# Routed slots 2 to 7 of a mixture of experts, taken in twos on TensorE

### What is the reference?

```python
route_prob = softmax(xt @ Ws + bs); p = max(route_prob); routes = argmax(route_prob)
h = gelu(einsum('td,edf->tef', xt, W1) + b1)          # 192 -> 768, all experts
out = einsum('tef,efd->ted', h, W2) + b2               # 768 -> 192
final = where(routes == 0, common, p * sel + (1 - p) * common)
```

### Which lines change?

For slots 2 to 7, `hidden` is cut into `hidden_high` (128-row part) and `hidden_low` (64-row part), and TensorE's order becomes, for two slots at once: both high parts, both low parts, the turns of the next two slots, down(j-1), down(j). Slots 0 and 1 keep the order they had. VectorE's order follows: both `gathered`, then two `result`. `hT` has three buffers in place of two, and ScalarE's wait for a free one goes by three.

```diff
-        hT = view(2, FF)
+        hT = view(3, FF)
...
-                if j >= 2:
-                    act.wait_ge(down_ready, TILES + j - 1)
+                if j >= 3:
+                    act.wait_ge(down_ready, TILES + j - 2)
...
-            for j in range(NR):
+            gathered(2)
+            gathered(3)
+            result(0)
+            for j in range(2, NR, 2):
                 if j + 2 < NR:
                     gathered(j + 2)
+                    gathered(j + 3)
+                result(j - 1)
                 result(j)
+            result(NR - 1)
...
-            def hidden(j):
+            def hidden_high(j):
...
+
+            def hidden_low(j):
+
+                e = expert(j)
                 for f in range(FC):
...
-            for j in range(NR):
-                hidden(j)
+            for j in range(2):
+                hidden_high(j)
+                hidden_low(j)
+                turn_rows(j + 2)
+            down(0)
+            for j in range(2, NR, 2):
+                hidden_high(j)
+                hidden_high(j + 1)
+                hidden_low(j)
+                hidden_low(j + 1)
                 if j + 2 < NR:
                     turn_rows(j + 2)
-                if j:
-                    down(j - 1)
+                    turn_rows(j + 3)
+                down(j - 1)
+                down(j)
             down(NR - 1)
```

More of the change, by code:

```diff
@@ L695, in hidden @@
                 act.wait_ge(hidden_ready, j + 1)
-                if j >= 2:
-                    act.wait_ge(down_ready, TILES + j - 1)
+                if j >= 3:
+                    act.wait_ge(down_ready, TILES + j - 2)
                 for f in range(FC):
-                    last = act.activation(hT[:, j % 2, f * P:(f + 1) * P], ps[:, l1_bank(j, f), l1_cols(f)], ACT.Gelu,
+                    last = act.activation(hT[:, j % 3, f * P:(f + 1) * P], ps[:, l1_bank(j, f), l1_cols(f)], ACT.Gelu,
                                           bias=bias[:, f:f + 1])
@@ L1416, in down @@
                 for f in range(FC):
-                    last = mm(ps[:, 4 + j % 2, 0:D], hT[:, j % 2, f * P:(f + 1) * P], w2[:, expert(j), f],
+                    last = mm(ps[:, 4 + j % 2, 0:D], hT[:, j % 3, f * P:(f + 1) * P], w2[:, expert(j), f],
                               start=(f == 0), stop=(f == FC - 1))
@@ L1495, in _ @@
                     pe.wait_ge(overflow_loaded, 64 * (o + 1))
-                    hidden(NR + o)
+                    hidden_high(NR + o)
+                    hidden_low(NR + o)
                     down(NR + o)
```

### Where does the old version spend its time?

One profiled execution on the slowest core, in us unless ns is written; L12 is line 12 of the kernel. 1 busy time (PEld: TensorE's weight loads), 2 busy tenths in 40 slices (PEclk: granted clock), 3 DMA queues, 4 the chain that ended last, 5 costly groups with the idle time before them and its releaser, 6 DMA issues.

```text
span 126.6 us, 2483 instructions
## 1 busy us (share of the span) xinstructions
PE 116.8 (92%) x902; PEld 93.3 (74%) x902; DVE 66.1 (52%) x226; ACT 51.3 (40%) x134; POOL 39.9 (32%) x66
## 2 busy tenths in 40 slices
PE   5997899999999999998889999999999999999930
PEld 2324555977877876997667559998999999999930
DVE  1289991642798974969651867358033123201130
ACT  4144433621558999233212673005522541551300
POOL 7200000220494910001420008781754462333150
PEclk9999999999999999999999999999999999999995
DMA  3999999999999999996003002485742201100010
GB/s 66 375 396 400 348 338 294 261 327 311 316 310 300 317 291 273 294 290 180 1 15 114 0 0 53 119 77 132 165 87 42 51 17 31 47 8 0 4 45 10
DMA packets 13287, 21.23 MB, mean 168 GB/s; under 512 B 1752, under 2 KB 9290, under 8 KB 13274
## 3 DMA queue, kind: packets, MB, share of 16 engines
q1 hardware_dynamic: 11978, 18.95, 49.2%
q0 software_dynamic: 1152, 1.93, 8.5%
q10 hardware_dynamic: 144, 0.17, 0.9%
HBM read 19.51 MB, written 1.97 MB: 170 GB/s over the span
## 4 chain that ended last, share of the span: by engine, by line
PE 81%; DVE 8%; DMA 4%; issue 2%; POOL 1%; SPq 1%; ACT 0%; POOLq 0%
PE ps L1417 13%; PE ps L1404 8%; PE ps L1152 7%; PE ps L1387 6%; PE ps L1216 6%; PE ps L1408 5%; DVE arena L766 5%; PE ps L1368 5%; DMA arena<-wtok_dram 4%; PE ps L1234 4%; PE ps L1103 4%; PE ps L1376 3%; PE ps L1288 2%; PE ps L1273 2%; PE ps L1316 2%; PE ps L1202 2%
## 5 line engine op out<-in xcount | busy, mean ns | idle before, releaser
L699 ACT ACTIVATE arena<-ps,b 128x128 f32<-128x128 f32 x48 | 13.3, 375 | 27.9 <-PE ps L1408 27.9
L452 POOL TENSOR_TENSOR rstd<-var,minus_half 128x2 f32<-128x2 f32 x8 | 5.6, 699 | 45.0 <-DVE var L788 23.5
L1417 PE MATMUL ps<-w,arena 128*128 128x192 f32 x96 | 17.0, 328 | 0.0
L1072 DVE SCALAR_TENSOR_TENSOR arena<-ps,arena 128x192 f32<-128x192 f32 x8 | 3.3, 418 | 25.3 <-PE ps L1417 21.5
L1417 PEld LDWEIGHTS ps<-w,arena 128*128 128x128 f32 x96 | 15.4, 190 | 0.2
L1152 PE MATMUL ps<-arena 128*128 128x193 f32 (+1 forms) x64 | 13.1, 342 | 1.3 <-DVE arena L766 1.3
L1152 PEld LDWEIGHTS ps<-arena 128*128 128x128 f32 (+1 forms) x64 | 10.2, 189 | 5.3 <-DVE arena L766 3.8
L766 DVE SCALAR_TENSOR_TENSOR arena<-arena,vec 128x192 f32<-128x192 f32 (+1 forms) x31 | 12.5, 418 | 1.7 <-ACT arena L565 0.9
L512 POOL DMA_INDIRECT out<-arena,tok_w x8 | 8.0, 1005 | 16.7 <-DVE arena L1072 16.7
L497 POOL DMA_INDIRECT arena<-expert_rows,tok_u x8 | 7.9, 984 | 13.2 <-DVE tok_u L999 11.1
L1404 PE MATMUL ps<-xr,w1a 128*128 128x128 f32 x96 | 12.0, 275 | 0.0
(11 more groups left out here) (183 smaller groups left out, 184.7 us busy)
## 6 DMA issues: line engine op xcount, KB each, us to landing
w<-w_dram SPq DMA_DIRECT2D x9, 576.0 KB, 12.7
w1a<-w1a_dram SPq DMA_DIRECT2D x9, 384.0 KB, 11.0
arena<-wtok_dram SPq DMA_DIRECT2D x7, 480.0 KB, 7.1
w1b<-w1b_dram SPq DMA_DIRECT2D x18, 96.0 KB, 11.4
arena<-xT_dram SPq DMA_DIRECT2D x6, 256.0 KB, 8.8
win<-win_dram SPq DMA_DIRECT2D x1, 676.5 KB, 11.6
token_base<-h SPq DMA_DIRECT2D x4, 96.5 KB, 3.2
expert_rows<-u SPq DMA_DIRECT2D x1, 384.0 KB, 2.6
```

What stands on the lines that cost most here:

```text
L699: last = act.activation(hT[:, j % 2, f * P:(f + 1) * P], ps[:, l1_bank(j, f), l1_cols(f)], ACT.Gelu, bias=bias[:, f:f + 1])
L1417: last = mm(ps[:, 4 + j % 2, 0:D], hT[:, j % 2, f * P:(f + 1) * P], w2[:, expert(j), f], start=(f == 0), stop=(f == FC - 1))
```

### What were the times without the change?

| what | value |
|---|---|
| measured, median of 3 | 128.33 us |
| profiled execution, its own time | 128.47 us |
| its span | 126.6 us |
| TensorE (PE) busy | 116.8 us, 92% |
| VectorE (DVE) busy | 66.1 us, 52% |
| ScalarE (ACT) busy | 51.3 us, 40% |
| GpSimd (POOL) busy | 39.9 us, 32% |
| PE's share of the chain that ended last | 81% |
| granted TensorE clock, mean | 0.987 of full speed |

### What happened to the run time?

Run time went down by 0.68%.

| what | before | after |
|---|---|---|
| first comparison, median of 4 runs each | 128.32 us | 127.63 us |
| ratio, with 95% interval | | 0.9932 [0.9917, 0.9947] |
| second comparison, later, median | 128.65 us (11 runs) | 127.49 us (6 runs) |
| ratio, with 95% interval | | 0.9911 [0.9893, 0.9929] |
| span of the first profiled execution | 126.6 us | 125.8 us |

The kernel became faster, by 0.7 us in the first comparison and by 1.16 us in the second. Two rows of the table say little about the change. Of the 2.3 us by which PE busy fell, 1.6 us lie in the first 84 us (79.50 against 77.90 us busy), ahead of slot 2. The granted clock was 1.00 in both traces from 91.6 to 119.3 us, its upper level of 2.4 GHz, and its means differ only behind 123 us, where TensorE has no matmul left (0.54 against 0.66).

The account below looks back on a forecast made before the run. TensorE was taken to bound the kernel where the change acts. Per pair 0.13, 0.17 and 0.05 us, together about 0.35 us, three times 1.05 us saved, gave 127.3 us, range 126.8 to 127.9.

Parts of the forecast that it names:

- TensorE bounds this part: Slots 2 to 7: TensorE fills each 4.53 us slot period without waits, while ScalarE needs about 1.7 us of it.
- What a step costs: Going from 128-row to 64-row matmuls and back costs about 0.35 us, saved once for each of three pairs of slots.
- the step from the high to the low part: High part: takes 1.43 us against 1.30 for twelve instructions at down's scaled pace, so about 0.13 us goes here.
- the end of the low part: Behind the low part's last matmul: the next turn starts only at 93.93 us, about 0.17 us late.
- the first turn: Turn behind the low part: holds 0.16 us against 0.11 for the second, 0.05 us more.
- The rival of a slow low part: Low part: 0.0725 us an instruction is simply its pace; gain near 0.5 us, time about 127.8 us.
- No new waits: Between low(j) and down(j) TensorE has over 3 us of work against 1.7 of Gelu; third buffer keeps ScalarE from waiting.
- The way to slower: Each pair: a late gathered base or free buffer holds TensorE some 0.3 us, no gain, about 129.2 us; slower with 0.04.

### Why was the prediction right, and which of its terms were off?

The forecast was 127.3 us, 1.05 us faster than the 128.33 us of the kernel before, in a range of 126.8 to 127.9. Measured were 127.63 us in the first comparison (ratio 0.9932 [0.9917, 0.9947]) and 127.49 in a second, later one (0.9911 [0.9893, 0.9929]).

**The main cause.** TensorE loses time here each time that it goes from matmuls over 128 rows to matmuls over 64 rows and back, and the change halves the number of those steps in slots 2 to 7, from six to three. In the trace the stretch from slot 2's high part to the end of the last down fell from 28.76 to 27.67 us, 1.09 us, which is 0.36 us for each step removed. With the two parts back in slot order, and all else of the change kept, the kernel took 128.81 us against 128.61 for the kernel before, so the gain was gone. With the two parts in twos, but turns and downs one by one and two Gelu buffers as before, it took 127.49 against 128.61. Both of these runs kept the new order of VectorE, which so gives nothing by itself. With six steps more than in slot order it took 131.12 us, and its stretch was 2.36 us longer, 0.39 us a step.

**TensorE bounds this part: right.** From slot 2 to the last down no matmul or weight load is listed as waiting for another engine, before or after. The time saved on TensorE came out one for one: the kernel before and a second trace of the changed kernel both start the stretch at 91.63 us, and there the whole span fell from 126.6 to 125.5 us.

**What a step costs: the sum right, its terms a little off.** The forecast put 0.13 us on the step from the high to the low part, 0.17 us on the end of the low part and 0.05 us on the first turn. The trace of the changed kernel gives 0.09, 0.20 and 0.05. The high part was given too fast a pace, 0.109 us an instruction, scaled from down's columns; twelve more of them take 1.34 us, 0.112 each. The rest, 1.43 - 1.34 = 0.09, is the step. The two errors, 0.04 us too much and 0.03 too little, nearly cancel, so it is in part luck that 1.05 us came so near the stretch's 1.09. The forecast also counted a turn in all three pairs, but the last has none: there down's first matmuls pay, and that pair gained 0.40 us.

**The rival of a slow low part: ruled out.** The forecast left open that the low part's 0.0725 us an instruction is simply its pace, which would have left a gain near 0.5 us. Twelve more low instructions in a row cost 0.67 us, 0.056 each; what is over in a low part of 0.87 us, 0.20, is the step back.

**What the step is.** When the low part of slots 2 to 7 was run over all 128 rows (which computes something else), with the same buffers, order and waits, every part took 1.34 us and the first weight load of a part behind another started 0.11 us ahead of its matmul. At a change of rows the load starts together with its matmul (both at 93.03 us for a low part on 64 rows). The Trainium skill, in "TensorEngine Tiling (Array Packing)", section "Key Properties", states that changing the tiling mode, and not just the tile, drains TensorE. The traces agree: inside the low part the matmuls change from tile to tile at 0.056 us an instruction, half of the 0.112 over 128 rows, and the changes of mode cost 0.09 us going down and 0.25 to 0.30 coming back. How much of that is the emptying of the array and how much the weight load that no longer runs ahead stays open.

**No new waits: right, and the third buffer is why in one place.** With two buffers for the Gelu rows and turns and downs one by one, the Gelu of slots 3, 5 and 7 waited 1.39, 1.39 and 1.21 us for a down to free its buffer, and the last down stood idle for 0.15 us. The other downs did not wait. So the third buffer is worth about 0.12 us here, and taking turns and downs in twos nothing that the rows show. The way to slower that the forecast named, results in twos that come late and hold TensorE for 0.3 us in each pair, did not appear.

**The two comparisons.** The first gave 0.69 us and the second 1.16, and their intervals overlap; the forecast, 1.05 us, lies between. In the first, the profiled execution of the changed kernel began the stretch 0.34 us late, since a first load of weights took 5.77 us to land instead of 5.39, ahead of all changed code. But that execution was the slowest of four (127.38 to 127.72 us), and of the 0.47 us between the two gains 0.33 lie in the kernel before, which took 128.32 and then 128.65 us. What moved it is not shown. The stretch, 27.67 us in both traces of the changed kernel against 28.76, is the firmer measure.

### What carries over to other kernels?

Where matmuls over all rows alternate with row-tiled ones on a busy TensorE, collect the ones of a kind over several pieces of work: each trip to 64 rows and back cost 0.34 to 0.39 us here, as much as three fp32 matmul instructions of 128 columns at 0.112 us. Look for it in the trace by the distance from the last start of a group to the first of the next, and by weight loads that begin in the same moment as their matmul; the busy share will not show it, as PE counted as busy all the time from 91.6 to 119.3 us both before and after. When pieces are taken in twos, look at the consumer's buffers at the last piece, where less other work is left to hide a late release: with two buffers only the last down stood idle, for 0.15 us.

### What was not expected of the hardware?

The two directions differ: going from 128 to 64 rows cost 0.09 us, coming back 0.20 us ahead of the first full matmul, and 0.05 (a turn) to 0.10 us (a high part or a down) behind it. And kernels whose order on TensorE is the same up to slot 2 reached it between 91.60 and 91.97 us in the seven traces here. One load of the first weights took 5.37 to 5.77 us to land in them, and the start of the stretch followed it to within 0.04 us: what that load loses moves the whole profiled execution, by up to 0.4 us, a third of the 1.16 us gained in the second comparison.
